# Gather indices copied on VectorE instead of GpSimd, and conv 2's scatter matmuls merged over three bf16 parts, in a graph network kernel

### What is the reference?

```
# network 1, two graph convolutions
norm = dis[src] * ew * dis[dst]
h    = relu(segment_sum((x @ W1.T)[src] * norm, dst) + b1)
out  = segment_sum((h @ W2.T)[src] * norm, dst) + b2          # conv 2
x    = layernorm(x + out)
# network 2, encoders, then two rounds of
e = e + ln(mlp([e, n[src], n[dst]]));  n = n + ln(mlp([n, segment_sum(e, dst)]))
# then a decoder and x = layernorm(x + decoded)
```

### What does the change do?

1. **Indices.** GpSimd's copies (L821, L823) go. VectorE copies all 8 columns of a step at once, three steps of indices ahead of the loop, and then at the head of its step j the indices of step j+3, after waiting that the gather of step j-5 has landed. GpSimd waits on VectorE's signal `v_ix` in place of its own `g_ix`, and its wait for a landed gather goes.
2. **Conv 2 (g2), scatter.** TensorE runs one matmul of 48 columns per tile over the three parts side by side (8 in place of 24), into 48 columns of `psw` per tile. ScalarE's copy of `psw` to `sg` goes in g2. In its place VectorE adds the three parts with a `reduce_sum` from PSUM into `sg` and signals `a_seg`. It stands after `Oh` and before `sel` in VectorE's step.

```diff
-        g_ix, s_blank = mark("e_gix"), mark("e_blank")
+        v_ix, s_blank = mark("e_vix"), mark("e_blank")
...
-            SP_ = 128 if FS == 80 else FS
+            SP_ = 128 if FS == 80 else 3 * FS if near and not mlp else FS
...
                             k = (b - L_GA) % 8
-                            if expand:
-                                done(eng, p_pre, j, L_GA + 8)
-                            else:
-                                done(eng, v_msg, j, L_GA + 8)
-                            done(eng, g_ix, j, L_GA)
-                            landed(eng, s_g, GA, i, b, L_GA + 7)
+                            done(eng, v_ix, j, L_GA)
+                            done(eng, p_pre if expand else v_msg, j, L_GA + 8)
                             settle(eng, s_m[1])
                             for s in range(GA):
                                 eng.indirect_dma_start(out=gt[k][:, s, :], out_offset=None, in_=table[:, :],
                                                        in_offset=bass.IndirectOffsetOnAxis(ap=ix[k][:, s:s + 1], axis=0),
                                                        ).then_inc(s_g[k].sem, 16)
-                                last = eng.tensor_copy(ix[(k + 1) % 8][:, s:s + 1], srcT[:, bass.ds((j - L_GA + 1) * G + s, 1)])
-                            last.then_inc(g_ix.sem, 1)
-                    eng.tensor_copy(ix[0][:, 0:GA], srcT[:, 0:GA]).then_inc(g_ix.sem, 1)
...
                 def dve(eng):
                     eng.tensor_copy(columns, iow[:, :])
+                    for k in range(3):
+                        eng.tensor_copy(ix[k][:, :], srcT[:, k * G:k * G + G]).then_inc(v_ix.sem, 1)
...
+                    def indices(j, b):
+
+                        eng.tensor_copy(ix[(b + 3) % 8][:, :], srcT[:, bass.ds((j + 3) * G, G)]).then_inc(v_ix.sem, 1)
+
                     def step(j, i, b):
+                        if stage(j, 0):
+                            landed(eng, s_g, GA, i, b, 5)
+                            indices(j, b)
...
+                        if thin and stage(j, L_SEG):
+                            k = (b - L_SEG) % 2
+                            done(eng, p_seg, j, L_SEG)
+                            landed(eng, s_so, 1, i, b, L_SEG + 2)
+                            eng.reduce_sum(sg[k][:, :].rearrange("p (t f) -> p t f", t=G),
+                                           psw[:, 0:G * SP_].rearrange("p (t n f) -> p t f n", t=G, n=3), axis=AX.X
+                                           ).then_inc(a_seg.sem, 1)
                         if stage(j, L_LN):
...
-                        if stage(j, L_SEG):
+                        if stage(j, L_SEG) and not thin:
...
-                                for n in range(3 if thin else 1):
-                                    last = eng.matmul(psw[:, SP_ * t:SP_ * t + FS], P[k][:, s, :], Rp[k][:, s, n, :] if thin else R[k][:, s, :],
-                                                      start=n == 0, stop=n == 2 or not thin)
+                                if thin:
+                                    last = eng.matmul(psw[:, SP_ * t:SP_ * t + SP_], P[k][:, s, :],
+                                                      Rp[k][:, s, :, :].rearrange("p n f -> p (n f)"), start=True, stop=True)
+                                else:
+                                    last = eng.matmul(psw[:, SP_ * t:SP_ * t + FS], P[k][:, s, :], R[k][:, s, :],
+                                                      start=True, stop=True)
```

More of the change, by code:

```diff
@@ L922, in step @@
                                                   ALU.mult).then_inc(v_ln.sem, 1)
-                    drive(eng, step, L_SUM if mlp and summed else L_LN)
+                    drive(eng, step, L_SUM if mlp and summed else L_SEG if thin else L_LN)
                 def table_parts(eng):
@@ L1077, in edge_loop @@
                     m.passed(NIST)
-                g_ix.passed(NIST + 1)
+                v_ix.passed(NIST + 3)
                 for m in (a_h, p_pre, p_x, a_sq, v_ln) if mlp else ():
```

### What does the profiler show before the change?

How to read it: one execution, slowest core, us unless ns; L and a number is a source line. 1 busy time by engine, 2 the same in 40 slices (tenths; PEclk the granted TensorE clock), 3 DMA queues, 4 the chain that set the end, 5 groups by cost and what they waited for, 6 DMA issues and landing times. The chain is left out here.

```text
span 18119.2 us, 353439 instructions
## 1 busy us (share of the span) xinstructions
PE 13301.6 (73%) x95144; PEld 10759.4 (59%) x95144; DVE 9511.5 (52%) x28331; ACT 3049.3 (17%) x5120; POOL 14425.3 (80%) x23987
## 2 busy tenths in 40 slices
PE   3777777777689999976777777767667667667775
PEld 2555555555479999974555555555545555555554
DVE  5444444444378888875445454445554444444444
ACT  1222222222200000001111111111111111111111
POOL 6888888888778888876888888888778888888886
PEclk5555555555589999996777777777776776777776
DMA  3222222222211111113555555555444444444442
GB/s 107 60 61 59 61 60 60 61 59 61 61 37 28 27 27 28 27 24 107 147 148 150 147 149 149 146 148 150 119 117 126 125 124 126 124 125 126 125 125 70
DMA packets 1973701, 1714.60 MB, mean 95 GB/s; under 512 B 1266475, under 2 KB 1436319, under 8 KB 1972431
## 3 DMA queue, kind: packets, MB, share of 16 engines
q10 hardware_dynamic: 939256, 958.97, 16.3%
q0 software_dynamic: 394560, 282.16, 9.7%
q1 hardware_dynamic: 639488, 469.70, 9.2%
HBM read 1096.56 MB, written 615.90 MB: 95 GB/s over the span
## 5 line engine op out<-in xcount | busy, mean ns | idle before, releaser
L818 POOL DMA_INDIRECT s_gt<-ta_d,s_ix x6448 | 6329.1, 982 | 1621.3 <-issue 967.9
L818 POOL DMA_INDIRECT g_gt<-xs_d,g_ix x3224 | 3158.7, 980 | 807.0 <-issue 483.6
L687 DVE TENSOR_TENSOR s_P<-psw,dlT 128x1024 f32<-128x1024 f32 x806 | 987.2, 1225 | 4106.8 <-PE psw L1055 4062.8
L1033 PE MATMUL pair<-ident,s_gt 128*128 128x128 f32 x3224 | 781.5, 389 | 2760.8 <-DMA s_gt<-ta_d,s_ix 2759.7
L1008 PE MATMUL pair<-g_part,g_Oh 128*128 128x224 bf16 x25389 | 2542.2, 261 | 238.9 <-DVE g_sel L851 211.7
L1008 PEld LDWEIGHTS pair<-g_part,g_Oh 128*128 128x128 bf16 x25389 | 2431.8, 99 | 279.4 <-issue 203.8
L1055 PEld LDWEIGHTS psw<-s_R,s_P 128*128 128x128 f32 x12896 | 2118.2, 247 | 734.3 <-issue 734.3
L818 POOL DMA_INDIRECT g_gt<-ys_d,g_ix x2015 | 1990.1, 988 | 583.6 <-POOL g_ix L821 325.6
L1033 PEld LDWEIGHTS pair<-ident,s_gt 128*128 128x128 f32 x3224 | 506.2, 194 | 3016.2 <-issue 1873.4
L1055 PE MATMUL psw<-s_R,s_P 128*128 128x64 f32 x12896 | 1998.8, 323 | 2.2 <-DVE s_R L920 1.4
L1055 PEld LDWEIGHTS psw<-g_R,g_P 128*128 128x128 f32 x6448 | 1405.3, 330 | 612.9 <-issue 612.9
(11 more groups left out here) (333 smaller groups left out, 18150.3 us busy)
## 6 DMA issues: line engine op xcount, KB each, us to landing
s_dl<-dl_d SPq DMA_DIRECT2D x404, 512.0 KB
seg_d<-s_sg ACTq DMA_DIRECT2D x806, 256.0 KB
s_Bw<-tb_d ACTq DMA_DIRECT2D x3224, 48.0 KB
s_Bw<-tb_d SPq DMA_DIRECT2D x3224, 48.0 KB
seg_d<-g_sg ACTq DMA_DIRECT2D x403, 320.0 KB
z_d<-g_rT ACTq DMA_DIRECT2D x403, 256.0 KB
s_z<-z_d ACTq DMA_DIRECT2D x403, 256.0 KB, 2.8
s_gt<-ta_d,s_ix POOLq DMA_INDIRECT x6448
```

Of the source, the lines that this page charges most:

```text
L687: return eng.tensor_tensor(P[:, :, :], bc(columns.rearrange("p (o e) -> p o e", o=1), [128, G, 128]), bc(dlT[:, bass.ds(j * G, G)].rearran ...
L818: eng.indirect_dma_start(out=gt[k][:, s, :], out_offset=None, in_=table[:, :], in_offset=bass.IndirectOffsetOnAxis(ap=ix[k][:, s:s + 1], a ...
L1033: eng.matmul(ps[k][:, 128 * q:128 * q + 128], rows[:, 128 * q:128 * q + 128], ident[:, :], start=q == 0, stop=False, is_transpose=True, sk ...
```

### How fast was the old version?

| | |
|---|---|
| median of 3 runs | 18072.75 us (18071.34 to 18078.55) |
| the profiled execution's own time | 18121.37 us |
| its span | 18119.2 us |
| mean granted TensorE clock | 0.702 |
| busy in the span: PE, DVE, ACT, POOL | 13301.6, 9511.5, 3049.3, 14425.3 us |

### What was predicted before the run?

GpSimd's gathers were taken to set the pace, shared with TensorE in g2. Savings of 1712 us in g1, s0 and s1 less 701 us lost in g2 gave 1011 us less, 17060 us, range 16650 to 17900.

### What happened to the run time?

The edit saved 7.4% of the run time.

The changed kernel takes 16742.18 us (median of 4 runs, 16738.46 to 16747.78), the kernel before 18072.04 in the same comparison. The ratio is 0.9264, with a 95% interval of 0.9248 to 0.928. The prediction said 17060, so the change is 318 us better than forecast. It lies inside the stated range (16650 to 17900) but outside the 16900 to 17300 of the likeliest case, and within 25 us of the rival "the clock stays full in g2" (16720), though the clock did not stay quite full.

The account below looks back on a forecast made before the run.

Parts of the forecast that it names:

- the likeliest case: Whole kernel: 17060 us, own range 16900 to 17300, with clock falls in about half of g2's steps; chance 0.45.
- the clock stays full in g2: Rival for g2: no clock falls, 8.35 us a step, total 16720 us; chance 0.27.
- What bounds the kernel: GpSimd's gathers set the pace: 11.45 us a step in g1, 11.51 s0, 11.52 s1; shared with TensorE in g2.
- Part 1, the head: Start of GpSimd's step in g1, s0, s1: no longer than any other gap, so 10.03 us a step.
- The first bound: GpSimd's step without index copies and with a covered head: 10.03 us, the value taken.
- The exposed head: Rival: GpSimd's step keeps a 0.81 us head, 10.75 us a step, total 17870 us; chance 0.15.
- TensorE at half clock in s0: TensorE's half-clock steps of 10.5 us add 0.1 us a step in s0, giving 10.15.
- Part 2, the chain: g2: fetch, scatter, addition, sel and next fetch run in sequence, 8.35 us a step, TensorE idle for 1.95.
- The clock: g2: 1.95 us idle brings clock falls in about half the steps, 1.67 us each, adding 0.85 a step.
- if the clock there stays above 0.95: Sign of being wrong: g2's mean granted clock above 0.95, where near 0.8 was expected.
- The slower rival: g2 falls to half clock and stays there, 14.75 us a step, total 19300 us; chance 0.05.
- The indices relieve nothing: Rival: gathers keep 1.33 us with or without copies, only the head goes, total 18170 us; chance 0.04.

Follow-up runs that it names:

- the short copy: Changed kernel with one 16-element copy from PSUM into an unused tile ahead of g2's addition; 17152.61 us, ratio 0.9488.
- the three runs of the table: Changed kernel (16742.18 us), the same with a 16-element copy ahead of g2's addition (17152.61 us), and with that addition done twice (17445.39 us).
- part 1 alone: Changed kernel with g2's old scatter and ScalarE's copy restored and no addition, VectorE still copying the indices; 16136.35 us, ratio 0.8914.
- part 2 alone: Kernel before with g2's 48-column scatter and VectorE's addition, indices still copied on GpSimd as before; 18586.07 us, ratio 1.0268.
- one copy on GpSimd: Changed kernel, but GpSimd instead of VectorE copies all 8 index columns at once, three steps ahead; 16928.69 us, ratio 0.9364.
- eight copies: Changed kernel, but GpSimd instead of VectorE copies one index column behind each gather, three steps ahead; 17656.65 us, ratio 0.9767.

### Why was the prediction right, and where it was off?

- **What bounds the kernel** was right: gathers set the pace of g1, s0 and s1, and still do.
- **Part 1, the head**: right. The first bound, 10.03, was the value taken, and 10.00 came. The exposed head (10.75) is out: every head shows the gap of 0.30, and the two runs with copies three steps ahead show that the old head was the wait for GpSimd's own copy. This agrees with what the Trainium skill, page "TensorE: Matmul & The Clock Gate", section "Architectural detail: the array is 16× 32×32, not 1× 128×128", says of a queue of instructions in front of GpSimd, as far as one head needs it: the gap there is 0.30 as at any other gather. The depth that the page gives is not shown by any run here.
- **TensorE at half clock in s0**: the term was too careful. 0.12 was added for s0 and 0.02 for s1; the step is 10.02 in both, and with g1's 0.03 this is 80 of the 372 us that the passes and the stretches between came out better than forecast (1792 against 1712).
- **Part 2, the chain**: right in every link. The row shows 8.32 with 1.92 idle, where 8.35 and 1.95 were predicted, and the addition takes 0.48 until sel starts (6507.16 to 6507.64). One reading of the rows was wrong, without harm to the sum: in the step of the earlier trace rows sel did not run while TensorE was busy. It starts at 6518.28, after the scatter has ended at 6517.99, and TensorE then idles for 1.59 us. In the pass before this was not the common case, since TensorE waited 211.7 us for sel in all.
- **The clock**: this is the step that failed, by size. "With 1.95 us in each step I expect a fall in about half of the steps", 0.85 us a step. There were 55 falls in 403, and at the predicted 1.67 each they cost 0.23. One of the prediction's own signs of being wrong came true with it: "if the clock there stays above 0.95", and it was 0.97. That idle time before the fetch brings falls, and the price of a single one, were right. These rows show a fall after 1.92 idle (7.86 against 6.20), and the stretch behind it with a granted clock of 0.50:

```profile
4662.16 0.36 PE L1064 MATMUL psw<-g_Rp,g_P 128*128 128x48 bf16 x8
4664.44 7.86 PE L1017 MATMUL pair<-g_part,g_Oh 128*128 128x224 bf16 x63 [1.92 <-DVE g_sel L846]
```

```profile
4665.00:4668.00 3.00, 3.00 (x19) 2.43 (x17) 2.10 (x7) 0.00 (x0) 0.61 (x1) 0.50 0.12 15
```

The difference, 0.62 x 403 = 250 us, is the larger part of the miss; g2 was forecast at +701 and came at +390. The other 61 are the 0.03 of the chain and GpSimd's lead, which shortens its own distance by some 50 us and comes back in part after the pass (281 us to the first gather of s0 in place of 257). The reasoning went from two idle times of 1.6 us to all those of 1.95, as if length alone counted. It doesn't: the kernel before fell after 25 of its 62 idle times of 1.5 us or more, while the changed kernel fell after none of those from 1.8 to 1.9, 125 in number, and after 55 of the 266 above 1.9.

The traces show what the two kernels have in common. Between two fetches lies the scatter too, and it is longer before, 0.75 us against 0.36:

```profile
6547.47 0.75 PE L1055 MATMUL psw<-g_Rp,g_P 128*128 128x16 bf16 x24
```

Counted from the first matmul of the scatter to the next fetch, the fall of the earlier trace rows came after 2.35 us (6547.47 to 6549.82) and the one above after 2.28 (4662.16 to 4664.44). In 392 steps of each pass, taken this way, no fall of the kernel before followed one of 37 distances from 2.0 to 2.25 us and 25 followed one of 62 above; the changed kernel has 103 such shorter ones with no fall and 289 above 2.25 with 55. The shortest distance with a fall behind it is 2.27 us before, 2.28 in the changed kernel and 2.27 with the short copy. So the changed kernel's median of 2.26 lies just under the distances that were followed by falls. Long distances do not all bring one: the earlier trace rows have 2.34 without a fall, and 2.28 has none at 6508.94. Whether the kind of matmuls in the scatter (24 of 16 columns before, 8 of 48 now) matters beside its length was not tried.
- **Rivals.** "The clock stays full" was within 25 us but not right in its reason, since the clock does fall at idle times of this length, and at 0.08 us more in most steps. The advice quoted for it from the Trainium skill, page "TensorE: Matmul & The Clock Gate", section "Why this matters for your kernels", to avoid longer idle gaps, is not enough by the three runs of the table: idle gaps of 1.90 to 2.36 us were followed by 55 to 384 falls. The slower rival, a g2 stuck at half clock, was far off: behind each fall the clock came back, even with 384 of them. "The indices relieve nothing" is out by part 1 alone.

Against the median the miss is 318 us and not 372, since the profiled execution before was 49 above its median and the one after 4 below.

### What carries over to other kernels?

An instruction moved to another engine brings its waits along, and they hold up what stands behind it in that engine's queue: the same addition cost 1.14 us a step less behind sel than ahead of it. A gain that comes out as forecast can hide a loss inside the same change; here undoing the second part gave a further 3.8% (ratios 0.9264 and 0.8914). A queue that waits for its own last instruction at the head of each step pays for that wait each time, and preparing the data some steps ahead removes it without another engine.

### What did the runs show of the hardware?

- A copy of 0.20 us between two gathers on GpSimd costs 0.085: the idle gap falls from 0.30 to 0.15, and the gather behind a copy takes 0.98 in place of 0.94.
- The granted clock answers steeply to a regular idle time: 0.08 us more of it raised the falls from 55 to 279 in 403 steps and the step by 1.01 us. The median idle time does not fix the count. With the same 1.90 us part 2 alone had 98 falls, one copy on GpSimd 97 and eight copies 96. In each of these three, 48 steps have a distance of 2.34 us or more from scatter to fetch, which the changed kernel never has, and 30 or 31 of the falls came behind them; but the others, 65 to 68, are still more than 55.
- The record of the granted clock can be missing for the start of an execution, and the stretch then reads 1.00: in the changed kernel g1 is shown at 1.00, with matmuls as long as at 0.50 (L1031's have a mean of 438 ns, as L1022's before).
